# One of sixteen scan states fed by GpSimd and ScalarE, and two waits moved ahead of the input product

**Profiler page.** One profiled execution on the slowest core, in us unless ns is written; L12 is line 12 of the kernel. 1 busy time (PEld: TensorE's weight loads), 2 busy tenths in 40 slices (PEclk: granted clock), 3 DMA queues, 4 the chain that ended last, 5 costly groups with the idle time before them and its releaser, 6 DMA issues. The chain is left out here.

```text
span 4187.0 us, 39891 instructions
## 1 busy us (share of the span) xinstructions
PE 3476.5 (83%) x9265; PEld 1354.0 (32%) x9424; DVE 3867.8 (92%) x2838; ACT 2243.8 (54%) x2692; POOL 3141.4 (75%) x1786
## 2 busy tenths in 40 slices
PE   3888888888888888888888888888888888886888
PEld 1333333333333333333333333333333333332222
DVE  3999999999999999999999999999999999996555
ACT  2333333345666655566555665556655566554665
POOL 3888888888888888888888888888888888883000
PEclk9999999999999999999999999999999999998999
DMA  5555455555555545555455554555545554542332
GB/s 153 169 173 173 166 168 178 180 180 176 171 172 169 171 162 168 167 169 169 164 165 168 171 168 161 169 168 166 169 163 171 165 170 167 166 157 97 116 114 90
DMA packets 250058, 677.96 MB, mean 162 GB/s; under 512 B 55840, under 2 KB 74016, under 8 KB 249856
## 3 DMA queue, kind: packets, MB, share of 16 engines
q1 hardware_dynamic: 249984, 677.10, 49.6%
HBM read 620.69 MB, written 22.74 MB: 154 GB/s over the span
## 5 line engine op out<-in xcount | busy, mean ns | idle before, releaser
L603 POOL TENSOR_TENSOR prod<-hst,c_sb 128x1024 f32<-128x1024 f32 x1024 | 2416.3, 2360 | 606.2 <-DVE hst L1343 583.3
L1343 DVE TENSOR_TENSOR_SCAN hst<-dA,psum 128x1024 f32<-128x1024 f32 x1024 | 2340.1, 2285 | 83.5 <-DVE psum L1332 24.4
L1051 PE MATMUL psum<-prod,ident 128*128 128x512 f32 x4096 | 1993.3, 610 | 1.7 <-POOL prod L603 1.7
L1332 DVE TENSOR_TENSOR psum<-dtu,psum 128x1024 f32<-128x1024 f32 x1024 | 1236.9, 1208 | 3.0 <-POOL dtu L639 3.0
L745 ACT ACTIVATE dA<-dt,wpost 128x1024 f32<-128x1024 f32 x768 | 872.3, 1143 | 416.3 <-DVE hst L1343 408.2
L1041 PE MATMUL psum<-bcp,select 128*128 128x512 bf16 x1889 | 594.2, 390 | 587.9 <-DVE hst L1343 571.1
L1051 PEld LDWEIGHTS psum<-prod,ident 128*128 128x128 f32 x4096 | 799.3, 195 | 668.5 <-issue 519.1
L1041 PEld LDWEIGHTS psum<-bcp,select 128*128 128x128 bf16 x2048 | 140.2, 98 | 1365.3 <-DVE hst L1343 1258.9
L1071 PE MATMUL psum<-xin,wpre 128*128 128x512 f32 (+1 forms) x960 | 394.8, 615 | 25.6 <-DMA xin<-R 23.2
L789 ACT ACTIVATE raw<-psum 128x512 f32<-128x512 f32 x128 | 75.9, 594 | 458.2 <-PE psum L1071 458.2
L1454 DVE TENSOR_TENSOR hid<-hid,gbc 128x1024 f32<-128x1024 f32 x128 | 152.7, 1221 | 117.1 <-ACT hid L992 116.9
(11 more groups left out here) (154 smaller groups left out, 2219.5 us busy)
## 6 DMA issues: line engine op xcount, KB each, us to landing
c_sb<-bc_rows SPq DMA_DIRECT2D x1024, 512.0 KB, 3.7
gbc<-gate_rows SPq DMA_DIRECT2D x64, 512.0 KB, 7.5
xin<-stage SPq DMA_DIRECT2D x192, 128.0 KB, 3.7
wpre<-wall_dram_m SPq DMA_DIRECT2D x48, 322.0 KB, 4.2
xin<-R SPq DMA_DIRECT2D x64, 128.0 KB, 3.6
bc_rows<-rows SPq DMA_DIRECT2D x64, 128.0 KB, 3.7
wpre<-wall_dram_m SPq DMA_DIRECT2D x16, 386.0 KB, 4.4
b_parts<-b_parts SPq DMA_DIRECT2D x64, 96.0 KB, 3.7
```

What stands on the lines that cost most here:

```text
L603: nc.gpsimd.tensor_tensor(prod[g_par(s)][:], hst[s % 4][:], c_sb[s % 4][:], ALU.mult).then_inc(ph.prod, 1)
L1051: i = nc.tensor.matmul(ypsum[:, h, :], ident[:], prod[g_par(s)][:, h * HL:(h + 1) * HL], start=(s == 0), stop=(s == NS - 1))
L1332: nc.vector.tensor_tensor(bbc_flat[g_par(s)], dtu[q.par][:], bbc_flat[g_par(s)], ALU.mult).then_inc(ph.dbu, 1)
L1343: nc.vector.tensor_tensor_scan(hst[s % 4][:], dA[s % 4 if q.m1 else q.par][:], bbc_flat[g_par(s)], 0.0, ALU.mult, ALU.add).then_inc(ph.sca ...
```

**Starting point.**

| what | value |
|---|---|
| median of three runs | 4191.46 us |
| the profiled execution, and its span | 4188.81 us, 4187.0 us |
| VectorE (DVE) busy | 3867.8 us (92%) |
| TensorE (PE) busy | 3476.5 us (83%) |
| GpSimd (POOL) busy | 3141.4 us (75%) |
| ScalarE (ACT) busy | 2243.8 us (54%) |
| ScalarE's decay of one Mamba-1 state, mean | 1143 ns |

**Task.**

```python
def selective_scan(u, dt, A, Bm, Cm, Dp):          # state h: one value per channel and state index s of 16
    def step(h, inp):
        u_t, dt_t, B_t, C_t = inp
        h = jnp.exp(dt_t[..., None] * A) * h + (dt_t * u_t)[..., None] * B_t[:, None, :]
        y_t = jnp.einsum('bds,bs->bd', h, C_t)
        return (h, y_t)
    _, ys = jax.lax.scan(step, h0, xs)
    return ys.transpose(1, 0, 2) + u * Dp
```

**Patch.** For state 8 (`OWN`) TensorE's spread and VectorE's product fall away. A DMA spreads the row B_8 from DRAM into the SBUF tile `b_row`, GpSimd multiplies it by `dtu` into `own_in` after its product of state 4, ScalarE writes the decay of state 8 into the PSUM tile that the spread would have used, once the scan of state 6 has read it, and the scan reads the decay from PSUM and the input from `own_in`. For Mamba-2 this decay is computed in addition to the shared one. For the other 15 states the waits on `da` and `prod` stand before VectorE's input product instead of before its scan. Counts of `bbc`, `dbu` and `da` are adapted (15 per pass).

```diff
@@ -79,7 +79,7 @@
 def decays(m):
-    return NS * m.n + -(NS - 1) * FIRST1 if m.m1 else m.n
+    return (NS - 1) * m.n + -(NS - 2) * FIRST1 if m.m1 else m.n
 def over_scans(eng, body):
@@ -124,6 +124,12 @@
 N_CONSTS = 6
 POOL_LINKS = 2
+OWN = 8
+
+
+def fed(q, s):
+
+    return (NS - 1) * q.n + s + 1 - (1 if s > OWN else 0)
@@ -217,6 +223,8 @@
             tmp = sb("tmp", [P, HL], to=st)
             y1 = sb("y1", [P, L], to=st)
             logs = sb("logs", [P, L], to=st)
+            b_row = sb("b_row", [P, L], to=st)
+            own_in = sb("own_in", [P, L], to=st)
             projd = sb("projd", [P, HL], to=st)
             b_cols = sb("b_cols", [P, P], to=st)
             b_rest = sb("b_rest", [P, P], to=st)
@@ -317,6 +325,7 @@
                 self.m_mm, self.m_ev, self.sq, self.rstd, self.xp = of("m_mm"), of("m_ev"), of("sq"), of("rstd"), of("xp")
                 self.gsq, self.grs = of("gsq"), of("grs")
                 self.poly_in = of("poly_in")
+                self.b_row, self.own_b, self.own_a = of("b_row"), of("own_b"), of("own_a")
                 self.dbu, self.scan, self.y1, self.poly, self.dt, self.dtu = (
                     of("dbu"), of("scan"), of("y1"), of("poly"), of("dt"), of("dtu"))
                 self.pads = of("pads")
@@ -427,7 +436,7 @@
                 sp.wait_ge(ph.parts_out, 16 * (m.n + 1))
                 carry_wait(sp, passed)
-                wait(sp, ph.bbc, NS * (m.n - 1))
+                wait(sp, ph.bbc, (NS - 1) * (m.n - 1))
                 sp.dma_start(bcp[m.par][0:3 * NS, :], parts_dram[m.par]).then_inc(ph.bcp, 16)
             def load_c(q, s):
@@ -438,6 +447,13 @@
                     carry_wait(sp, passed)
                 wait(sp, ph.prod, g - 3)
                 sp.dma_start(c_sb[s % 4][:], bc_dram[q.par][NS + s:NS + s + 1, :].broadcast_to([P, L])).then_inc(ph.c_in[s % 4], 16)
+
+            def load_own(q):
+
+                sp.wait_ge(ph.bc_rows, 16 * (q.n + 1))
+                carry_wait(sp, passed)
+                wait(sp, ph.own_b, q.n)
+                sp.dma_start(b_row[:], bc_dram[q.par][OWN:OWN + 1, :].broadcast_to([P, L])).then_inc(ph.b_row, 16)
             def load_x(b):
@@ -482,6 +498,8 @@
                     if s == 8 and q.image_in(MID_MEAN) is not None:
                         store_x1(q.image_in(MID_MEAN))
                     load_c(q, s)
+                    if s == 2:
+                        load_own(q)
             over_scans(sp, body)
             for p in range(2):
@@ -609,6 +627,11 @@
                     wait(pool, (ph.shift0, ph.shift1)[1 - m.par], 64 * (before.half + 1))
                     nc.gpsimd.tensor_tensor(stage[:], image_of(R, m), rstd[:], ALU.mult).then_inc(ph.xp, 1)
+                def own_input(q):
+
+                    pool.wait_ge(ph.b_row, 16 * (q.n + 1))
+                    nc.gpsimd.tensor_tensor(own_in[:], dtu[q.par][:], b_row[:], ALU.mult).then_inc(ph.own_b, 1)
+
                 def split(m):
                     pool.wait_ge(ph.b_cols, 16 * (m.n + 1))
@@ -626,6 +649,7 @@
                     pool.wait_ge(ph.poly, 4 * m.n + 2 * h + 2)
                     if h == 0:
                         wait(pool, ph.da, decays(m + -1))
+                        wait(pool, ph.own_a, m.n - 1)
                         wait(pool, ph.dtu, 2 * (m.n - 1))
                     nc.gpsimd.tensor_tensor(dt[m.par][:, cols], relu[:, cols], logs[:, cols], ALU.add).then_inc(ph.dt, 1)
@@ -635,7 +659,7 @@
                     pool.wait_ge(ph.dt, 2 * m.n + h + 1)
                     if h == 0:
                         pool.wait_ge(ph.us, 2 * m.n + 1)
-                        wait(pool, ph.dbu, NS * (m.n - 1))
+                        wait(pool, ph.dbu, (NS - 1) * (m.n - 1))
                     nc.gpsimd.tensor_tensor(dtu[m.par][:, cols], dt[m.par][:, cols], us[m.par][:, 0, cols], ALU.mult).then_inc(ph.dtu, 1)
                 def gated(m):
@@ -680,6 +704,8 @@
                         product(q, s)
                         if not first and s == 2:
                             gated(q + -1)
+                        if s == 4:
+                            own_input(q)
                         if left > 0 and s == split_slot:
                             split(q + 1)
                         if left > 0 and s in dt_slots:
@@ -733,12 +759,22 @@
             def scan_part():
+                def own_decay(q):
+
+                    o = V_A + (OWN if q.m1 else 0)
+                    a = wpost[q.par][:, o:o + 1]
+                    act.wait_ge(ph.scan, NS * q.n + OWN - 1)
+                    nc.scalar.activation(bbc_flat[g_par(OWN)], dt[q.par][:], ACT.Exp, scale=a).then_inc(ph.own_a, 1)
+
                 def decay(q, s):
                     g = NS * q.n + s
                     if s == 0:
                         act.wait_ge(ph.dt, 2 * q.n + 2)
                         act.wait_ge((ph.wpost0, ph.wpost1)[q.par], 16 * (q.half + 1))
+                    if s == OWN:
+                        own_decay(q)
+                        return
                     if q.k is None and q.n == FIRST1 and s < 4:
                         act.wait_ge(ph.scan, NS * FIRST1 - (NS if s == 0 else 0))
                     wait(act, ph.scan, g - 3)
@@ -930,6 +966,8 @@
                                 decay(q + 1, 0)
                             else:
                                 decay_all(q + 1)
+                        if not q.m1 and s == OWN - 2:
+                            own_decay(q)
                         if left > 0 and s == 3:
                             tables(q + 1, s)
                         if left > 0:
@@ -1041,6 +1079,8 @@
                         last = nc.tensor.matmul(bbc[g_par(s)][:, h, :], select[:, s, :], bcp[q.par][:, h * HL:(h + 1) * HL],
                                                 start=True, stop=True)
                     last.then_inc(ph.bbc, 1)
+
+                assert 0 < OWN < NS - 1
                 def sum_states(q, s, h):
                     g = NS * q.n + s
@@ -1166,9 +1206,9 @@
                     for s in range(NS):
                         lag = (q, s - 2) if s >= 2 else None if first else (q + -1, NS - 2 + s)
                         for h in range(2):
-                            if h == 0 and s + 1 < NS:
+                            if h == 0 and s + 1 < NS and s + 1 != OWN:
                                 spread_b(q, s + 1)
-                            elif h == 0 and left > 0:
+                            elif h == 0 and s + 1 == NS and left > 0:
                                 spread_b(q + 1, 0)
                             if lag:
                                 sum_states(*lag, h)
@@ -1328,18 +1368,24 @@
                     g = NS * q.n + s
                     if s == 0:
                         dve.wait_ge(ph.dtu, 2 * q.n + 2)
-                    dve.wait_ge(ph.bbc, g + 1)
-                    nc.vector.tensor_tensor(bbc_flat[g_par(s)], dtu[q.par][:], bbc_flat[g_par(s)], ALU.mult).then_inc(ph.dbu, 1)
-
-                def states(q, s):
-
-                    g = NS * q.n + s
                     if q.m1:
-                        dve.wait_ge(ph.da, decays(q) + (s + 1))
+                        dve.wait_ge(ph.da, decays(q) + (s + 1 - (1 if s > OWN else 0)))
                     elif s == 0:
                         dve.wait_ge(ph.da, q.n + 1)
-                    dve.wait_ge(ph.dbu, g + 1)
                     wait(dve, ph.prod, g - 3)
+                    dve.wait_ge(ph.bbc, fed(q, s))
+                    nc.vector.tensor_tensor(bbc_flat[g_par(s)], dtu[q.par][:], bbc_flat[g_par(s)], ALU.mult).then_inc(ph.dbu, 1)
+
+                def states(q, s):
+
+                    g = NS * q.n + s
+                    if s == OWN:
+                        dve.wait_ge(ph.own_a, q.n + 1)
+                        dve.wait_ge(ph.own_b, q.n + 1)
+                        wait(dve, ph.prod, g - 3)
+                        nc.vector.tensor_tensor_scan(hst[s % 4][:], bbc_flat[g_par(s)], own_in[:], 0.0, ALU.mult, ALU.add).then_inc(ph.scan, 1)
+                        return
+                    dve.wait_ge(ph.dbu, fed(q, s))
                     nc.vector.tensor_tensor_scan(hst[s % 4][:], dA[s % 4 if q.m1 else q.par][:], bbc_flat[g_par(s)], 0.0,
                                                  ALU.mult, ALU.add).then_inc(ph.scan, 1)
@@ -1371,7 +1417,8 @@
                         for j in range(4):
                             step_size(q, j)
                     for s in range(NS):
-                        input_term(q, s)
+                        if s != OWN:
+                            input_term(q, s)
                         if left > 0 and s in mid_steps:
                             step_size(q + 1, mid_steps[s])
                         states(q, s)
```

More of the change, by code:

```diff
@@ L1330, in input_term @@
                         dve.wait_ge(ph.dtu, 2 * q.n + 2)
-                    dve.wait_ge(ph.bbc, g + 1)
+                    if q.m1:
+                        dve.wait_ge(ph.da, decays(q) + (s + 1 - (1 if s > OWN else 0)))
```

(17 more changed lines are left out.)

**After the run.** Change in run time: -3.2%.

The changed kernel takes 4056.76 us (4055.62 to 4057.92) against 4191.68 us before (4189.44 to 4192.07): a ratio of 0.9679, 95% interval 0.9662 to 0.9696, 134.9 us less. The profiled execution's span is 4053.8 us.

What follows compares the result with a forecast made beforehand. VectorE was taken to bound the sixteen-state scans, at least 57.2 us for each of 64 passes. 4191 - 82 (state 8's product) - 55 (waits) = 4054 us; predicted 4055 us, range 4020 to 4105 us.

Steps and rivals of the forecast that it cites:

- State 8, by the distance from product to scan, 82 us: VectorE loses state 8's input product: 1.29 us less in 48 Mamba-1 passes, 1.24 us in 16 Mamba-2 passes, 82 us.
- The waits, about 55 us: Decay and product-count waits, moved ahead of VectorE's product, hide behind the previous scan: about 55 of 83.5 us idle back.
- Four state buffers absorb a late product: GpSimd's extra 2360 ns product stays off the path: 51.5 us of work in a pass of about 56 us.
- The rival that I named: GpSimd, bunched by its extra product, paces each pass: 1.15 us more, 74 us in all, 4265 us; chance of slower 0.04.
- ScalarE and the new form of scan: ScalarE has 3.5 us for about 1.1 us of state 8's decay work; the PSUM-decay scan takes what the present one takes.

**Why the prediction was right, and where two of its steps were not.**

**The main cause.** VectorE was busy or between two of its own instructions during the whole of the scans, and 134.9 us left that path: one product per pass less, and less time between a product and its scan in the 15 others. With only the two waits moved ahead the kernel took 4139.56 us instead of about 4191.4 us, 51.8 us less; giving state 8 to GpSimd and ScalarE on top of that took off another 82.8 us, down to 4056.76 us. The forecast was 82 us for state 8, 55 us for the waits, and 4055 us in all. The profile of one pass says the same: 58.31 us before, 57.25 with the waits alone, 55.98 with both, in the 40 looped Mamba-1 passes (looped: the counts that are waited for are computed in registers; in the other passes they are constants).

**State 8, by the distance from product to scan, 82 us: right in the end, wrong as a term by itself.** I added the two parts as if each would give its sum alone. State 8 alone, with both waits left behind the product, gave 39.8 us (4151.63 us). The trace of that run shows 0.19 us of idle time before nearly every scan and 122.7 us in all, against 83.5 us before. The cause is how the counts are numbered: with 15 spreads per pass but 16 products of GpSimd, the count of GpSimd's products has to be computed in a register of its own in nearly all states, and this sum stood behind the wait for VectorE's product, where nothing hides it. With only the product-count wait moved ahead, the sum with it, the time fell to 4100.58 us, though GpSimd's work was the same. Moving the waits is thus worth 51.8 us without state 8 and 94.9 us with it. That the sum of 82 and 55 us came out all the same was luck: the new register sums cost about 43 us (82.8 against 39.8 us for state 8), I had not foreseen them, and the moved waits took them off the path again.

**The waits, about 55 us: right in size, and its reason only in part.** The 55 us were an estimate between none and all of the 83.5 us of idle time before the scans, not added up from rows. I had read that Mamba-2, without the decay wait, is 0.05 us quicker from product to scan. The decay wait alone, moved ahead, gave 40.7 us (4150.65 us); the product-count wait alone gave 3.5 us (4187.86 us), which can't be told from none. It isn't the number of waits: with the source in the order product, decay, product count the distance is 1.24 to 1.25 us in the passes with constant counts, and with decay, product, product count it is 1.29 to 1.30 us. The compiled order shows the difference. In the first case the scan itself carries the wait for the product, and a separate semaphore instruction ahead of it the two others; in the second the semaphore instruction carries the wait for the product, and the scan, with the decay wait, comes one instruction behind it. That one instruction costs 0.05 us; a fulfilled wait ahead of the one that blocks costs nothing that shows. The 0.19 us of idle time before some scans, which I used without an explanation, was the register sum of states 0 to 2 in looped passes. It is worth 0.3 us a pass: 58.31 against 58.01 us in passes with constant counts. What the chip does in the 0.05 us of an instruction behind the wait stays open.

The Trainium skill, "Perfetto Trace Analysis", section "Identifying Dependency Chains", says that an instruction that waits for several engines may get separate semaphore instructions in front of it. The runs agree: with constant counts such an instruction stands ahead of each scan that has several waits, and 0.05 us hang on which wait it carries. It has no line in the views of the profile; the starts of its neighbours and the compiled order show it. The Trainium skill's page "VectorE: DVE Perf Modes", section "The DRAIN you can't avoid", has a chain of copies in which a semaphore after each costs no time. No run here tests that, as every product and scan updates a semaphore in all kernels. What the runs price are instructions between a wait and the scan: 51.8 us came from moving two waits.

**"Four state buffers absorb a late product": wrong, though the changed kernel didn't suffer.** I judged GpSimd by its sum, 51.5 us in a pass of 56, and by the buffers between it and VectorE. With GpSimd's new product made twice, the kernel took 4189.3 us, 132.5 us more, with GpSimd busy for 91% of the looped Mamba-1 passes, as much as in the changed kernel (1920.6 and 1904.9 us of 2100). The way back to VectorE isn't the buffers: TensorE takes its work in order, waits for GpSimd's product of an earlier state (3.00 us in a looped Mamba-1 pass), and so comes late with the spread of B for state 9, for which VectorE waited 1.94 us. In the changed kernel that spread is ready 1.44 us before VectorE wants it, and TensorE had waited 0.29 us for VectorE ahead of it: a margin of 1.73 us. The forecast rested on this margin, and I had not worked it out, so that the changed kernel didn't suffer was luck. By that margin the second product should cost 0.70 us in such a pass, and it cost 2.05 us. Behind its wait of 3.00 us TensorE's granted clock was at its lower level (1.2 instead of 2.4 GHz), and its four sums took 3.44 us instead of 1.98 us; to the spread this adds 1.29 us. That the wait brought the clock down is not shown by a run that changes the wait alone; in the Mamba-2 passes, where TensorE waited 1.71 us and the clock stayed up at this place, the second product cost 0.89 us. The rival that I named, GpSimd pacing the pass, was one such product away.

**ScalarE and the new form of scan: right.** VectorE never shows a wait for the decay of state 8. The scan that reads its decay from PSUM and its input from SBUF takes 2265 ns against 2286 ns.

**What to carry to other kernels.**

On an engine that is always busy, look at the distance from the start of one instruction to the start of the next, not only at busy and idle time, and then at the compiled order between them: put waits that are fulfilled early, and the arithmetic of their counts, ahead of the producing instruction, so that only its own completion is waited for behind it, and by the consuming instruction itself. Where waits must stay, name the one that blocks first and look where the compiler puts it. When counts of semaphores change from one common step per pass to different ones, look again at the register arithmetic: it was worth more than half of the gain of the work that was removed. Before an engine off the path is given more work, find its nearest consumer that works in order and serves the bound engine, and compare the added time with the margin at that place, not with the engine's free time per pass. Look at the granted clock there too: a late TensorE can also be a slower one.

**What the runs showed of the hardware.**

- A register sum between the wait for VectorE's product and the scan costs about 0.1 us (1.30 to 1.40 us in looped passes, 1.24 to 1.33 us where the decay wait was moved).
- A separate semaphore instruction that carries the wait for the product, with the scan behind it, costs 0.05 to 0.07 us (1.30 and 1.31 us against 1.24 us where the scan carries that wait). The same semaphore instruction with fulfilled waits, ahead of the scan that carries the blocking one, costs nothing that shows (1.24 us with it and without it).
- Waits ahead of the product are hidden by the scan that runs: scan to product is 2.20 us with one wait there and with three.
- An extra 2.36 us on GpSimd, which was 91% busy in these passes, cost 2.05 us in a looped Mamba-1 pass and 0.89 us in a looped Mamba-2 pass.
- After a wait of 3.00 us TensorE ran its four 128x512 sums with a granted clock of 0.56 of full speed (1.00 before and after), in 3.44 us instead of 1.98 us. After a wait of 1.71 us in another pass the clock was 1.00, and they took 1.98 us. No run changed this wait alone.
